# Shared experts' cross attention: biases as a VectorE addition and in folded weights, not as one-row matmuls

### What does this kernel compute?

```python
def _mha(q, k, v, Wq, bq, Wk, bk, Wv, bv, Wo, bo):      # H = 16, dh = 16, D = 256
    qh = (q @ Wq + bq).reshape(Bq, Lq, H, dh)
    kh = (k @ Wk + bk).reshape(Bq, -1, H, dh)
    vh = (v @ Wv + bv).reshape(Bq, -1, H, dh)
    scores = jnp.einsum('bqhd,bkhd->bhqk', qh, kh) / jnp.asarray(np.sqrt(dh), q.dtype)
    attn = jax.nn.softmax(scores, axis=-1)
    out = jnp.einsum('bhqk,bkhd->bqhd', attn, vh).reshape(Bq, Lq, Dm)
    return out @ Wo + bo
...
out = _mha(x, o, o, c_Wq, c_bq, c_Wk, c_bk, c_Wv, c_bv, c_Wo, c_bo)   # o: the 16 slots after the experts
...
x = x + _L0_ffn_ref(_layernorm(x), ...)
```

### What was edited?

The row of c_bq times the keys is computed on all 128 partitions (the column is broadcast as the weights), and VectorE adds it to the scores as it moves them from PSUM to SBUF; maximum and difference then read SBUF. The one-row product of the scores is gone. c_bo divided by 16 is added to every row of VWo, once a batch, by a one-row product inside the fold; the 16 heads' weights sum to 16, so the output carries c_bo without its own product. VectorE's reciprocal now stands between the maximum and the difference.

```diff
@@ -991,14 +991,15 @@
                 return mem2.enter_context(nc.sbuf_tensor(f"se_{name}", shape, dt))
 
             Kbd, Vbd = sb2("Kbd", [P, KC, P]), sb2("Vbd", [P, KC, P])
-            WqK, VWo, rowb = sb2("WqK", [P, 2, KC, HSL]), sb2("VWo", [P, 2, KC, D]), sb2("rowb", [1, 2, HSL])
+            WqK, VWo, rowb = sb2("WqK", [P, 2, KC, HSL]), sb2("VWo", [P, 2, KC, D]), sb2("rowb", [P, 2, HSL])
             e_, pT = sb2("e", [P, 2, 2, HSL]), sb2("pT", [P, 2, 2, KC, P])
             top, total, inv = sb2("top2", [P, 2, 2 * NH]), sb2("total2", [P, 2, 2 * NH]), sb2("inv2", [P, 2, 2 * NH])
             xn_ready, xnT_psum, xnT_ready, bd_ready, fold_psum, fold_ready = (sem(f"c_{n}") for n in (
                 "xn_ready", "xnT_psum", "xnT_ready", "bd_ready", "fold_psum", "fold_ready"))
             s_psum, s_ready, e_ready, p_ready, pT_psum, pT_ready, out_psum, x_done = (sem(f"c_{n}") for n in (
                 "s_psum", "s_ready", "e_ready", "p_ready", "pT_psum", "pT_ready", "out_psum", "x_done"))
-            top_ready, total_ready, inv_ready = sem("c_top_ready"), sem("c_total_ready"), sem("c_inv_ready")
+            top_ready, total_ready, inv_ready, biased, share_ready = (sem(f"c_{n}") for n in ("top_ready", "total_ready", "inv_ready", "biased", "share_ready"))
+            cbo_share = sb2("cbo_share", [1, D])
             NPAIR = NT // 2
             PER = TB // 2
             XB, SB, PB, OB, FB = 0, 2, 4, 6, 7
@@ -1033,21 +1034,24 @@
                                     dve.tensor_tensor(dst[:, c, :].rearrange("p (h s) -> p h s", s=NS_), bd[:, :].rearrange("p (h s) -> p h s", s=NS_),
                                                       src[:, c, b * NS_:(b + 1) * NS_].unsqueeze(1).to_broadcast([P, P // NS_, NS_]), ALU.mult).then_inc(bd_ready, 1)
                         i, ahead = n % 2, (n + 1) % 2
-                        s4 = ps[:, SB + ahead, :].rearrange("p (g s) -> p g s", s=NS_)
                         e4, e4_ahead = (e_[:, j, :, :].rearrange("p a (h s) -> p (a h) s", s=NS_) for j in (i, ahead))
                         if pair(n + 1):
                             dve.wait_ge(s_psum, n + 2)
-                            dve.tensor_reduce(top[:, ahead, :], s4, AX.X, ALU.max).then_inc(top_ready, 1)
+                            wait(dve, pT_psum, n)
+                            dve.tensor_tensor(e_[:, ahead, :, :], ps[:, SB + ahead, :].rearrange("p (a n) -> p a n", a=2),
+                                              rowb[:, (n + 1) // PER % 2, :].unsqueeze(1).to_broadcast([P, 2, HSL]), ALU.add).then_inc(biased, 1)
                         if pair(n):
                             dve.wait_ge(e_ready, n + 1)
                             dve.tensor_reduce(total[:, i, :], e4, AX.X, ALU.add).then_inc(total_ready, 1)
                         if pair(n + 1):
-                            dve.wait_ge(top_ready, n + 2)
-                            wait(dve, pT_psum, n)
-                            dve.tensor_tensor(e4_ahead, s4, top[:, ahead, :].unsqueeze(2).to_broadcast([P, 2 * NH, NS_]), ALU.subtract).then_inc(s_ready, 1)
+                            dve.wait_ge(biased, n + 2)
+                            dve.tensor_reduce(top[:, ahead, :], e4_ahead, AX.X, ALU.max).then_inc(top_ready, 1)
                         if pair(n):
                             dve.wait_ge(total_ready, n + 1)
                             dve.reciprocal(inv[:, i, :], total[:, i, :]).then_inc(inv_ready, 1)
+                        if pair(n + 1):
+                            dve.wait_ge(top_ready, n + 2)
+                            dve.tensor_tensor(e4_ahead, e4_ahead, top[:, ahead, :].unsqueeze(2).to_broadcast([P, 2 * NH, NS_]), ALU.subtract).then_inc(s_ready, 1)
                         if pair(n + 4):
                             normalise(n + 4, 0)
                         if pair(n):
@@ -1063,6 +1067,7 @@
 
                 @block.scalar
                 def _(act):
+                    act.activation(cbo_share[:, :], cbo_row[:, :], ACT.Copy, scale=1.0 / NH).then_inc(share_ready, 1)
                     for n in STEPS:
                         if pair(n + 3):
                             act.wait_ge(xnT_psum, n + 4)
@@ -1072,7 +1077,7 @@
                         if part < 3 and 0 <= b < B:
                             act.wait_ge(fold_psum, 3 * b + part + 1)
                             if part == 0:
-                                act.activation(rowb[:, b % 2, :], ps[0:1, FB, 0:HSL], ACT.Copy).then_inc(fold_ready, 1)
+                                act.activation(rowb[:, b % 2, :], ps[:, FB, 0:HSL], ACT.Copy).then_inc(fold_ready, 1)
                             else:
                                 act.activation((None, WqK, VWo)[part][:, b % 2, :, :], ps[:, FB, :].rearrange("p (c n) -> p c n", c=KC), ACT.Copy).then_inc(fold_ready, 1)
                         if pair(n + 1):
@@ -1097,28 +1102,29 @@
                         wait(pe, fold_ready, 3 * b + part)
                         if part == 0:
                             for c in range(KC):
-                                ins = pe.matmul(ps[0:1, FB, c * P:(c + 1) * P], cols[:, 5, c:c + 1], Kbd[:, c, :], start=True, stop=True)
+                                ins = pe.matmul(ps[:, FB, c * P:(c + 1) * P], cols[:, 5, c:c + 1].to_broadcast([P, P]), Kbd[:, c, :], start=True, stop=True)
                         if part == 1:
                             for m in range(KC):
                                 for c in range(KC):
                                     ins = pe.matmul(ps[:, FB, m * HSL + c * P:m * HSL + (c + 1) * P], w["cWqT"][:, c, m * P:(m + 1) * P], Kbd[:, c, :],
                                                     start=True, stop=True)
                         if part == 2:
+                            pe.wait_ge(share_ready, 1)
                             for c in range(KC):
-                                ins = pe.matmul(ps[:, FB, c * D:(c + 1) * D], Vbd[:, c, :], w["cWo"][:, c, :], start=True, stop=True)
+                                pe.matmul(ps[:, FB, c * D:(c + 1) * D], Vbd[:, c, :], w["cWo"][:, c, :], start=True, stop=False)
+                                ins = pe.matmul(ps[:, FB, c * D:(c + 1) * D], ones_row[:, :], cbo_share[:, :], start=False, stop=True)
                         ins.then_inc(fold_psum, 1)
 
                     def scores(n):
                         b = n // PER
                         pe.wait_ge(xnT_ready, n + 1)
-                        wait(pe, s_ready, n - 1)
+                        wait(pe, biased, n - 1)
                         if n % PER == 0:
                             pe.wait_ge(fold_ready, 3 * b + 2)
                         for a in range(2):
                             dst = ps[:, SB + n % 2, a * HSL:(a + 1) * HSL]
                             for kc in range(KC):
-                                pe.matmul(dst, xnT[:, kc, (n % 2 * 2 + a) * P:(n % 2 * 2 + a + 1) * P], WqK[:, b % 2, kc, :], start=(kc == 0), stop=False)
-                            ins = pe.matmul(dst, ones_row[:, :], rowb[:, b % 2, :], start=False, stop=True)
+                                ins = pe.matmul(dst, xnT[:, kc, (n % 2 * 2 + a) * P:(n % 2 * 2 + a + 1) * P], WqK[:, b % 2, kc, :], start=(kc == 0), stop=(kc == KC - 1))
                         ins.then_inc(s_psum, 1)
 
                     for n in STEPS:
@@ -1144,8 +1150,7 @@
                             for a in range(2):
                                 dst = ps[:, OB, a * D:(a + 1) * D]
                                 for c in range(KC):
-                                    pe.matmul(dst, pT[:, (n - 1) % 2, a, c, :], VWo[:, b % 2, c, :], start=(c == 0), stop=False)
-                                ins = pe.matmul(dst, ones_row[:, :], cbo_row[:, :], start=False, stop=True)
+                                    ins = pe.matmul(dst, pT[:, (n - 1) % 2, a, c, :], VWo[:, b % 2, c, :], start=(c == 0), stop=(c == KC - 1))
                             ins.then_inc(out_psum, 1)
```

### Where does the old version spend its time?

How to read it: one execution, slowest core, us unless ns; L and a number is a source line. 1 busy time by engine, 2 the same in 40 slices (tenths; PEclk the granted TensorE clock), 3 DMA queues, 4 the chain that set the end, 5 groups by cost and what they waited for, 6 DMA issues and landing times. The chain is left out here.

```text
span 9707.5 us, 110601 instructions
## 1 busy us (share of the span) xinstructions
PE 7148.5 (74%) x31008; PEld 4114.1 (42%) x31008; DVE 6482.5 (67%) x20160; ACT 2559.9 (26%) x3973; POOL 437.4 (5%) x321
## 2 busy tenths in 40 slices
PE   6999999977998996555526556566565678898596
PEld 1333333236964664333313333333343345565364
DVE  6777777741045666554699999999999468644201
ACT  3555555542022332111101111111111123222121
POOL 0000000000000000000000000000000034200202
PEclk8999999987588998776656566566565789998698
DMA  2222222210400000000000000000000000001123
GB/s 59 28 27 27 27 27 27 27 45 22 156 5 28 0 0 15 0 0 6 0 1 0 2 2 0 2 2 0 1 2 0 22 29 29 9 0 57 56 74 95
DMA packets 154046, 221.22 MB, mean 23 GB/s; under 512 B 41653, under 2 KB 108268, under 8 KB 151542
## 3 DMA queue, kind: packets, MB, share of 16 engines
q1 hardware_dynamic: 147574, 200.16, 8.8%
q0 software_dynamic: 6144, 16.79, 0.6%
HBM read 131.27 MB, written 34.47 MB: 17 GB/s over the span
## 5 line engine op out<-in xcount | busy, mean ns | idle before, releaser
L365 DVE TENSOR_REDUCE la_mx_half<-la_pM 128x1 f32<-128x512 f32 x2048 | 1329.7, 687 | 352.9 <-PE la_pM L568 348.2
L461 ACT ACTIVATE la_pt<-la_pS 128x1024 f32<-128x1024 f32 x1024 | 1024.3, 1025 | 802.3 <-PE la_pS L602 802.0
L568 PE MATMUL la_pM<-la_kS,la_qS 96*128 96x512 bf16 x2048 | 720.4, 391 | 39.7 <-DVE la_mx_half L365 19.9
L602 PE MATMUL la_pS<-la_qS,la_kS 99*128 99x512 bf16 x2048 | 613.3, 381 | 0.7
L616 PE MATMUL la_pO<-la_pt,la_v 128*17 128x512 f32 x4096 | 539.9, 599 | 0.0
L2185 PE MATMUL ds_ps<-ds_qm,ds_past 128*128 128x128 f32 x448 | 129.6, 442 | 521.8 <-issue 504.4
L1888 DVE SCALAR_TENSOR_TENSOR ds_states<-ds_states,ds_shrink,ds_update 128x256 f32<-128x256 f32 x1024 | 490.7, 479 | 0.0
L568 PEld LDWEIGHTS la_pM<-la_kS,la_qS 96*128 96x128 bf16 x2048 | 162.3, 97 | 751.0 <-DVE la_mx_half L365 671.0
L1882 DVE SCALAR_TENSOR_TENSOR ds_update<-ds_ks,ds_vs 128x256 f32 (+1 forms) x1024 | 427.0, 417 | 0.0
L1894 DVE TENSOR_REDUCE ds_peak<-ds_states 128x1 f32<-128x256 f32 x1024 | 423.0, 413 | 0.0
L2102 PE MATMUL ds_ps<-ds_wqkv,ds_xnT 128*128 128x512 f32 (+1 forms) x512 | 323.4, 775 | 30.2 <-ACT ds_xnT L1974 30.2
(11 more groups left out here) (527 smaller groups left out, 14402.3 us busy)
## 6 DMA issues: line engine op xcount, KB each, us to landing
se_eW<-in_eW SPq DMA_DIRECT2D x32, 1024.0 KB, 6.7
se_eWg<-in_eWg SPq DMA_DIRECT2D x16, 1024.0 KB, 9.1
re_w<-in_re_w SPq DMA_DIRECT2D x16, 1024.0 KB, 9.4
la_qS<-la_qp SPq DMA_DIRECT2D x128, 96.0 KB, 2.7
la_kS<-la_kp SPq DMA_DIRECT2D x128, 96.0 KB, 3.1
mw_w<-in_mw_w SPq DMA_DIRECT2D x4, 2304.0 KB, 13.4
x_sb<-in_x SPq DMA_DIRECT2D x8, 1024.0 KB, 12.0
la_qS<-la_qp SPq DMA_DIRECT2D x128, 64.0 KB, 3.1
```

Of the source, the lines that this page charges most:

```text
L365: dve.tensor_reduce(mx_half[:, w // NPART, w % NPART // 8, w % 8 // 2, w % 2:w % 2 + 1], pM[:, bank, :], AX.X, ALU.max).then_inc(turn_take ...
L461: act.activation(pt[:, u % 4, :, :], pS[:, 2 * pr:2 * pr + 2, :], ACT.Exp).then_inc(p_ready, 1)
L568: pe.matmul(pM[:, bank, :], qS[0:QK_ROWS, place, t * P:(t + 1) * P], kS[0:QK_ROWS, place, half * HALF:(half + 1) * HALF], start=True, stop ...
L602: ins = pe.matmul(pS[:, 2 * pr + jj, :], kS[0:QK_ROWS + 3, place, kt * P:(kt + 1) * P], qS[0:QK_ROWS + 3, place, half * HALF:(half + 1) * ...
```

### What were the times without the change?

| what | value |
|---|---|
| median of three runs | 9686.04 us (9682.83 to 9690.3) |
| the profiled execution's own time | 9709.3 us |
| its span in the profile | 9707.5 us |
| mean granted TensorE clock, whole span | 0.789 |
| PE busy, whole span | 7148.5 us (74%) |
| DVE busy, whole span | 6482.5 us (67%) |
| ACT busy, whole span | 2559.9 us (26%) |
| first to last x addition of the part that changes (L1061, 32 of them) | 2737.0 to 3007.7 us |
| 2720 to 2970 us of it: PE / DVE / ACT busy, granted clock | 245.73 / 119.07 / 61.91 us, 0.95 |

### What was expected?

TensorE was the limit before; afterwards VectorE's chain behind the output product sets the step. From 8.30 to a mean 7.2 us, 1.1 us less over 32 pairs, 35 us, minus 3 us for low clock: 9654 us, range 9632 to 9686.

### What happened to the run time?

New time over old: 0.9963, so close to no change.

The changed kernel takes 9648.57 us (median of six runs, 9645.02 to 9654.2) against 9684.01 us (six runs, 9681.01 to 9690.3): ratio 0.9963, 95% interval 0.995 to 0.9976. It is 35 us faster.

A forecast was written before the change was run, and what follows sets the result against it.

The forecast's parts named there:

- 32 us for the part: The 32 pairs of the changed stage: 1.1 us less a pair, 35 us, minus 3 us for low-clock stretches.
- The loop: From one x addition to the next: VectorE's chain 4.2 us plus transposes and output 2.6 us, a 6.8 us cycle.
- The price of a one-row product: TensorE loses eight one-row records a pair, 2.5 us of queue time; the output's bias products count 1.25 us.
- The step with the fold of VWo: One fold in four pairs gains bias products and holds TensorE: about 7.45 us for that step.
- give nothing more: The score's bias products on TensorE fall into its new idle time, so removing them adds no gain.
- took off 3 us for the whole part: Allowance for low-clock stretches in the changed stage: 3 us off the 35 us gain.
- the rival: Over half the pairs at 1.2 GHz, mean 9.8 us, kernel 9720 us; held unlikely, slower by over 0.2% given 0.08.
- The forecast mean of 7.2 us a pair: Average over the stage's pairs of 6.8 us, 7.6 us with masked copies and about 7.45 us with the fold.
- The end of the part: The last pairs of the stage got no term of their own: 1.1 us less each, like all 32.
- Later stages: Code behind the changed stage: the prediction named no change in time there.

### Why the prediction of 9654 us came out right, and where its steps were off

The forecast was 9654 us within 9632 to 9686; measured were 9648.57 us, 35 us less than before. The main cause of the gain is the output's bias alone: with c_bo in the folded weights, and the score's bias and VectorE left as they were, the kernel took 9649.62 us, ratio 0.9963, the same as the full change. The score's half alone, with the output's one-row products kept, gave 1.0008. From the first to the last of the 32 additions to x, the part took 257.9 us before, 216.4 us with the output's half alone and 215.9 us in full. So the one-row product at the end of the output lay on the loop that sets the step, and the one in the scores was paid for by the VectorE addition that replaced it.

That the total came within 6 us is in part luck. The forecast had 32 us for the part; between the additions to x alone it gained 42 us, and some 11 us were lost in stages that the change does not touch (the sum is below).

**The loop.** The prediction said that the step is not TensorE's sum but the loop x addition, softmax on VectorE, transposes, output product, x addition, and that it would go from 8.3 to 6.8 us. That mechanism was right. Measured: 6.67 us in two of the four steps of a batch, of them 4.25 us on VectorE (forecast 4.2) and 2.42 us on TensorE (forecast 2.6). Leaving the new addition out shortened these steps to 6.08 us, by the whole start-to-start time of one operation; a kernel bound by TensorE would not have moved. From 2720 to 2950 us TensorE's waits for the softmax product rose from 4.3 us (6 times) to 47.8 us (25 times).

**The price of a one-row product was set too low.** The forecast took 0.62 us each, 1.25 us for the output's two. Eight full records after one another take 1.73 us (2845.99 to 2847.72 in the changed kernel); the same eight with two one-row products took 3.27 us, as the kernel before shows:

```profile
2862.89 1.03 PE L1147 MATMUL se_ps<-se_VWo,se_pT 128*128 128x256 f32 x4
...
2866.16 0.66 PE L1092 MATMUL se_ps<-ident_sb,se_xn 128*128 128x128 f32 x4
```

That is 0.77 us each. The loop from the transposes to the x addition fell by 1.45 us, from 3.87 to 2.42. The weight loads showed 0.33 us of idle time at every change between full and one-row operands, so around a one-row product the loads overlapped less well with the matmuls. It is not cheap for having one row: over the stretch below its records took 0.44 us on average and its weight loads 0.19 us, against 0.41 us and 0.20 us with 128 rows. The Trainium skill, "TensorE: Matmul & The Clock Gate", section "LDWEIGHTS (loading the stationary operand)", says that the load goes by the columns of the weights and not by the contraction dimension; the trace agrees, 0.189 us for 1 row and 0.197 us for 128, each 128 columns. The groups of the kernel before, 2720 to 2970 us (busy us, mean ns, idle time before):

```profile
L1120 PEld LDWEIGHTS se_ps<-se_WqK,se_xnT 128*128 128x128 f32 x240 | 42.4, 197 | 13.9 <-issue 10.4
...
L1121 PEld LDWEIGHTS se_ps<-se_rowb,se_ones_row 1*128 1x128 f32 x120 | 18.2, 189 | 20.8 <-issue 20.8
```

**The step with the fold of VWo.** The forecast had 7.45 us, since the fold gains one-row products; it took 6.79 us. In this step TensorE did not wait, so its own work set the time, and it lost more one-row products' time than was taken: the scores' two alone were worth 1.64 us here (8.43 to 6.79). The prediction's sentence that the score's one-row products "give nothing more" failed for this step: with them kept and the output's gone it took 8.43 us, as long as before the change. The other three steps of the full change were together longer at full clock (20.8 us against 20.2), so that the score's half was worth 1.0 us a batch at full clock (28.6 to 27.6). The low clock in the full change's profile, 1.3 us in five of the batches, took that back; with the output's half alone one batch of seven lost 1.7 us to it.

**The clock.** The forecast took off 3 us for the whole part and saw the rival, a loss of the clock in over half the pairs, as unlikely. (It put that rival at 9720 us; by its own terms, 9.8 us a pair in place of 8.3, it is 9734 us.) It was in between: in five of six batches the step with the masked copies ran partly at 1.2 GHz and took 8.4 to 9.2 us instead of 7.49. TensorE had been idle 2.93 us ahead of it; the window showed a granted clock of 0.79. That costs about 1.3 us a batch (28.9 against 27.6), 6.6 us in the five. With the copies moved behind the softmax the gap was 2.12 us, one of six such steps lost the clock, and a batch took 26.8 us. The steps with 0.9 to 1.7 us of idle time kept their 6.67 us. But the length of the gap alone does not order the losses: with the score's half alone a gap of 2.78 us was followed by a loss in three of six steps, and without the new addition a gap of 2.34 us in five of six. Each of these counts is from one profile, so what decides whether a step loses the clock stays open. The forecast mean of 7.2 us a pair was met in these batches (28.9 / 4) because the cheaper fold and the dearer clock cancelled.

**The end of the part was taken like the rest.** The last three intervals between x additions took 27.5 us before and 17.4 us after; the forecast counted 1.1 us each for them. Before, then after, TensorE's rows of one such step:

```profile
2983.68 1.11 PE L1136 MATMUL se_ps<-ident_sb,se_e 128*128 128x128 f32 x4 [3.56 <-DVE se_e L1055]
2984.59 1.91 PE L1147 MATMUL se_ps<-se_VWo,se_pT 128*128 128x256 f32 x4
...
2989.58 1.22 PE L1148 MATMUL se_ps<-se_cbo_row,se_ones_row 1*128 1x256 f32 x2
```

```profile
2934.95 1.12 PE L1142 MATMUL se_ps<-ident_sb,se_e 128*128 128x128 f32 x4 [3.97 <-DVE se_e L1059]
2935.86 3.11 PE L1153 MATMUL se_ps<-se_VWo,se_pT 128*128 128x256 f32 x8
```

Both wait long ahead of the transposes and both then run at 1.2 GHz; two one-row products, which show as 1.2 us each there, are gone from the step, and the output product goes from 6.2 to 3.1 us. That is 10 us of gain where the forecast had 3.3.

**The sum.** Against the profile of before without disturbed batches, the first seven batches are 31.9 us shorter (230.4 to 198.5), the end 10.1 us, and the filling of the pipeline, from the part's first masked copy to its first x addition, 2.9 us (26.5 to 23.7). So the part gained 44.9 us. Outside it the changed kernel's profile is 2.0 us longer ahead and 9.2 us longer behind, which leaves 33.7 us between the spans, beside 35.4 us between the medians.

**Later stages were put at nothing.** Of the 9.2 us behind the part, 7.4 us are three stops of VectorE in a loop of a later stage whose source is the same in both kernels; the profile shows nothing that it waited for ("issue"). One stop, then this line in the changed kernel and in the second profile of the kernel before (count, busy us, mean ns, idle us before):

```profile
5639.20 0.29 DVE L1881 TENSOR_REDUCE ds_seen<-ds_prod 128x8 f32<-128x128 f32 x1 [2.56 <-issue]
```

```profile
L1881 DVE TENSOR_REDUCE ds_seen<-ds_prod 128x8 f32<-128x128 f32 x1023 | 284.7, 278 | 8.0 <-issue 8.0
```

```profile
L1876 DVE TENSOR_REDUCE ds_seen<-ds_prod 128x8 f32<-128x128 f32 x1023 | 284.0, 278 | 0.0
```

The same three stops, 2.4 to 2.7 us each, stand in the profiles of all four kernels with the score's half, also of the one in which the new addition itself is left out (7.3 to 7.6 us together), and in none of the other three profiles (the kernel before twice, and the output's half alone). So they come with the score's edits, and they are most of what makes the score's half alone look slower than before; why they come is not shown. The rest of the difference is within what two profiles of the unchanged kernel differ by (11 us behind the part, 3 us ahead of it).

### What carries over to other kernels?

In a loop over several engines, draw the loop from the timeline and ask of each removed operation whether it lies on it; an operation off it can be worth next to nothing, as half of the change was here. A bias that is constant over the inner loop belongs in a matrix that is folded once, not in a product of every step and not in an added operation on the engine that the loop waits for. When the bound moves off TensorE, look at its longest gaps: the steps that lost the clock here were mostly those with a rare piece of work at the head of the other engine's step. Work that nobody waits for soon belongs where that engine is idle anyway.

### What did the runs show of the hardware that was not expected?

- A one-row product among full ones costs 0.77 us for two records of 256 columns, against 0.43 us for the two records of a full one (1.73 us for eight); the weight loads stand idle 0.33 us ahead of it and behind it.
- The granted clock fell after 2.93 us of TensorE idle time in five of six places, after 2.78 us in three of six (the score's half alone), after 2.34 us in five of six (the new addition left out), after 2.12 us in one of six (the copies moved), and once after 1.97 us (the score's half alone). At the end of the part it fell after 3.97 and 3.56 us, but kept full speed after 3.37 us. It fell without such a gap too: in the kernel with the output half alone it fell in a step with the fold of VWo, where TensorE had not waited (10.12 us instead of 8.43), and in the first profile of before in two batches in which TensorE had stood idle 0.7 us.
- The full clock did not come back at once with busy work: in that first profile of before the granted clock was 0.50 from 2783.6 to 2800.4 us, with TensorE busy for all of those 16.8 us.
- With the score's edits VectorE stopped three times, for 2.4 to 2.7 us, in a later stage with the same source: so in all four kernels that have them, and not in the others.
- The clock losses differ between runs of one kernel: one profile of before had two batches of 41.2 and 38.1 us, another none.
